# A graph network layer pair on one core: edge products of a quad in two instructions, and the messages' triangle mask read from PSUM

**Trace summary.** One profiled execution on the slowest core, in us unless ns is written; L12 is line 12 of the kernel. 1 busy time (PEld: TensorE's weight loads), 2 busy tenths in 40 slices (PEclk: granted clock), 3 DMA queues, 4 the chain that ended last, 5 costly groups with the idle time before them and its releaser, 6 DMA issues. The chain is left out here.

```text
span 8246.9 us, 165889 instructions
## 1 busy us (share of the span) xinstructions
PE 5931.1 (72%) x30417; PEld 3856.0 (47%) x30418; DVE 5338.4 (65%) x19026; ACT 3926.0 (48%) x11530; POOL 5293.9 (64%) x4486
## 2 busy tenths in 40 slices
PE   5056666666666666577768788888788888887998
PEld 4044444444544444333345455555455555554444
DVE  8455555555555555455567777777777777776776
ACT  4022222222222222233357777777777777775333
POOL 0078888888888888722167777777777777775000
PEclk9566666666667667666689999999999999998998
DMA  3267777777777777777778888888788888786000
GB/s 142 61 106 107 107 106 107 107 107 106 107 107 106 107 107 107 93 263 279 269 221 227 224 226 226 228 224 229 221 229 223 228 224 230 223 227 182 28 19 18
DMA packets 1305738, 1331.36 MB, mean 161 GB/s; under 512 B 395583, under 2 KB 1175205, under 8 KB 1290425
## 3 DMA queue, kind: packets, MB, share of 16 engines
q0 software_dynamic: 370640, 628.26, 39.7%
q1 hardware_dynamic: 929504, 671.42, 29.2%
q10 hardware_dynamic: 5124, 27.73, 0.8%
HBM read 885.57 MB, written 441.17 MB: 161 GB/s over the span
## 5 line engine op out<-in xcount | busy, mean ns | idle before, releaser
L863 POOL DMA_INDIRECT arena_n<-tab_dram,idxs x2624 | 2568.0, 979 | 855.3 <-issue 760.6
L807 POOL DMA_INDIRECT lane_dram<-arena_e,idxq x1616 | 2517.8, 1558 | 523.9 <-issue 377.0
L1965 PE MATMUL ps<-arena_n 126*128 126x257 f32 x5234 | 1634.1, 418 | 428.2 <-DVE arena_e L1566 342.9
L1864 PE MATMUL ps<-arena_n,arena_r 128*128 x3232 | 1295.0, 570 | 354.9 <-ACT arena_r L947 353.2
L1965 PEld LDWEIGHTS ps<-arena_n 126*128 126x128 f32 x5234 | 889.9, 198 | 839.7 <-DVE arena_e L1566 479.2
L1864 PEld LDWEIGHTS ps<-arena_n,arena_r 128*128 128x128 f32 x3232 | 887.4, 288 | 627.6 <-issue 452.5
L1032 ACT ACTIVATE junk<-arena_e 128x256 f32<-128x256 f32 x2616 | 1070.4, 413 | 229.4 <-DVE arena_e L1566 224.9
L1858 PE MATMUL ps<-oh 128*128 128x128 f32 x3232 | 664.3, 369 | 712.2 <-DVE oh L1374 641.8
L1630 DVE SCALAR_TENSOR_TENSOR arena_e<-arena_e,rstd,ps 128x256 f32<-128x256 f32 x2608 | 1076.3, 476 | 31.6 <-DVE rstd L1636 29.5
L951 ACT ACTIVATE arena_e<-ps 128x256 f32<-128x256 f32 x1616 | 621.5, 385 | 942.5 <-PE ps L1864 911.6
L1858 PEld LDWEIGHTS ps<-oh 128*128 128x128 f32 x3232 | 572.1, 265 | 932.5 <-DVE oh L1374 840.4
(11 more groups left out here) (316 smaller groups left out, 7834.3 us busy)
## 6 DMA issues: line engine op xcount, KB each, us to landing
arena_n<-m_dram SPq DMA_DIRECT2D x2624, 126.5 KB
arena_e<-src_dram SPq DMA_DIRECT2D x1616, 64.0 KB
m_dram<-arena_e SPq DMA_DIRECT2D x49, 1413.5 KB, 4.9
m_dram<-arena_e SPq DMA_DIRECT2D x49, 1285.0 KB, 4.5
arena_n<-tab_dram,idxs POOLq DMA_INDIRECT x2624
hist_dram<-arena_r SPq DMA_DIRECT2D x163, 253.0 KB
arena_n<-rec_dram SPq DMA_DIRECT2D x1616, 2.0 KB
lane_dram<-arena_e,idxq POOLq DMA_INDIRECT x1616
```

The costliest lines, as they stand in the source:

```text
L807: nc.gpsimd.indirect_dma_start(out=lane_dram, in_=msgs[:, u, j, :], in_offset=None, out_offset=bass.IndirectOffsetOnAxis(ap=idxq[:, u, j:j ...
L863: nc.gpsimd.indirect_dma_start(out=feat[:, u, i, :], out_offset=None, in_=tab_dram, in_offset=bass.IndirectOffsetOnAxis(ap=idxs[:, u, i:i ...
L1864: mm(ps[:, 2 + j, 0:D], oh_t[:, q, j * P:(j + 1) * P], at(x_all, nt[u * G + j], D, MSG), start=True, stop=True).then_inc(m_x, 1)
L1965: mm(ps[:, bank_of(i), 0:HC], prods_t[0:KM, s % 2, j * P:(j + 1) * P], m_ring[0:KM, i, :], start=True, stop=True).then_inc(e_h, 1)
```

**Timings so far.**

- time, median of 3 runs: 8233.84 us (8233.63 to 8239.41)
- profiled execution: 8248.39 us, its span 8246.9 us
- busy, TensorE / weight loads: 5931.1 us (72%) / 3856.0 us (47%)
- busy, VectorE: 5338.4 us (65%)
- busy, ScalarE: 3926.0 us (48%)
- busy, GpSimd: 5293.9 us (64%)
- 700 to 3600 us (messages): GpSimd, VectorE, TensorE busy: 2351.84, 1544.05, 1871.32 us of 2900
- 4400 to 7400 us (edges): GpSimd, VectorE, TensorE busy: 2287.30, 2299.36, 2431.14 us of 3000

**Task.**

```python
# layer 0: messages, summed by edge_row
msgs = edge_val[:, None] * x[edge_col]
agg = jax.ops.segment_sum(msgs, edge_row, num_segments=N_NODES)
x = _layernorm(x + relu(agg @ W.T))
# layer 1: per edge, the products of two 20-wide projections, through Wk
npj = relu(layer_norm(node_feats @ Wp + bp, gp, betap))
kron = jnp.einsum('ea,ek->eak', npj[src], npj[dst]).reshape(En, -1)
kron = relu(layer_norm(kron @ Wk + bk, gk, betak))
kron_feat = segment_sum(kron, dst, num_segments=Vn)
# ... edge softmax of logits, context sums, GRU, final projection and norm
```

**Modification.** Two edits, both on VectorE. In the message stage the triangle mask is copied once from SBUF into PSUM (bank 7, its first 128 columns), and the search for equal sources reads it there. In the edge stage the products of a quad (128 x 504 elements in one instruction) are made by two instructions of two tiles each (128 x 252); the semaphore is raised after the second.

```diff
+            earlier_ps = ps[:, 7, 0:P]
...
-                        ins = stt(out=junk[:, j // 2, (j % 2) * P:(j % 2 + 1) * P], in0=src_row[:, u, j * P:(j + 1) * P], scalar=r[:, j, 0:1], in1=earlier_of,
+                        ins = stt(out=junk[:, j // 2, (j % 2) * P:(j % 2 + 1) * P], in0=src_row[:, u, j * P:(j + 1) * P], scalar=r[:, j, 0:1], in1=earlier_ps,
                                   op0=ALU.is_equal, op1=ALU.mult, accum_out=again[:, j:j + 1])
...
+            dve.wait_ge(act_steps, 1)
+            step(nc.vector.tensor_copy(earlier_ps, earlier_of))
             held = step.done
             prepare_messages(0)
...
-                tt(prods[:, s % 2, :].rearrange("p (j n a) -> p j n a", j=G, n=BN),
-                   feat[:, u, s * G:(s + 1) * G, PS0:PS0 + KA].unsqueeze(2).broadcast_to([P, G, BN, KA]),
-                   oh[:, u, s * P:(s + 1) * P].rearrange("p (j y) -> p j y", j=G)[:, :, s * BN:(s + 1) * BN]
-                   .unsqueeze(3).broadcast_to([P, G, BN, KA]), ALU.mult).then_inc(e_a, 1)
+                out = prods[:, s % 2, :].rearrange("p (j n a) -> p j n a", j=G, n=BN)
+                own_oh = oh[:, u, s * P:(s + 1) * P].rearrange("p (j y) -> p j y", j=G)[:, :, s * BN:(s + 1) * BN]
+                for lo in range(0, G, G // 2):
+                    ins = tt(out[:, lo:lo + G // 2],
+                             feat[:, u, s * G + lo:s * G + lo + G // 2, PS0:PS0 + KA].unsqueeze(2)
+                             .broadcast_to([P, G // 2, BN, KA]),
+                             own_oh[:, lo:lo + G // 2].unsqueeze(3).broadcast_to([P, G // 2, BN, KA]), ALU.mult)
+                ins.then_inc(e_a, 1)
```

**Estimate beforehand.** The prediction took GpSimd's indirect DMAs to bound both stages, and subtracted 22 us for the messages and 32 us for the gathers from 8234 us, giving 8180 us, between 8145 and 8222 us.

**Outcome.** Run time stayed within half a per cent, down by 0.43%.

The changed kernel takes 8203.26 us (median of 6 runs, 8201.74 to 8209.69) against 8236.98 us for the kernel before in the same comparison: a ratio of 0.9957, 95% interval 0.9946 to 0.9967, so 27 to 44 us less (34 us between the medians). Timed again later on another chip it took 8183.43 us against 8228.04 us, 0.9946 (0.9932 to 0.9960).

What follows compares the result with a forecast made beforehand.

Steps and rivals of the forecast that it cites:

- GpSimd's DMAs bound both stages: Message and edge stages: GpSimd's indirect DMAs set the end, so nearly every nanosecond added to one counts; VectorE has slack.
- VectorE instructions with two SBUF inputs hold GpSimd up: Both stages: such instructions delay GpSimd's access to SBUF, costing 76 us over all gathers and 29 us over all messages.
- The messages give back about 22 us: Message stage: with the mask in PSUM the search has one SBUF input, returning about 22 of 29 us.
- The gathers give back half of their holds, 32 us: Edge stage: two shorter product instructions leave GpSimd a gap, returning about half of the gathers' 76 us, say 32 us.
- VectorE pays for the second instruction in idle time, and all of the saving reaches the end: Edge stage: one more VectorE instruction per quad, 656 in all, costs only idle time; 22 and 32 us come off fully.
- The way to a slower time: Edge stage: each product instruction holds GpSimd once, gathers' 76 us double, about 8288 us; chance of slower 0.06.

**Why the range held, and the two terms of the sum did not.**

The main cause of the gain is the split of the products. With the split alone, the mask left in SBUF, the kernel was 46 us faster on one chip and 41 us on another, where the whole change was 45 us faster; with the mask alone it was 9 us faster (2 to 16). The split shortens GpSimd's gathers, from 979 to 958 ns on average with the split alone, because VectorE's products hold them up less. The forecast was 54 us and 8180 us; the measured gain was 34 us, to 8203 us, inside the range of 8145 to 8222 us. That it came this near is in part luck: one term of the sum was too large and the other too small, and of the 71.5 us by which the DMAs became shorter in the profile, some 33 us did not reach the end. Step by step:

**GpSimd's DMAs bound both stages.** This held for the kernel before. Its line of message DMAs and its line of gathers each fill their stage with work and with idle time, most of it a fixed 0.3 us of issue, and when they got shorter, so did the stages, by 15.6 and 42.5 us. For the changed kernel it holds less: in the first of its two profiles the gathers waited 58 us for TensorE, where it had been 26 us (27 us in the second).

**VectorE instructions with two SBUF inputs hold GpSimd up.** This held. In the kernel before, 291 gathers between 4200 and 7400 us were longer than 0.95 us by just what was left of a quad's products 0.13 us after the gather began, to 0.05 us. (The prediction took the whole rest of the instruction for the hold; of a search that had 0.40 us left when the message DMA began, the DMA lost 0.27 us.) The Trainium skill (SBUF — State Buffer, "Who interferes with whom") says that a VectorE instruction with two SBUF inputs contends with a GpSimd instruction that reads SBUF; the trace agrees. For the search the inputs decide: of the message DMAs between 900 and 3300 us in whose first 0.1 us a search began, all 36 were held in the kernel before, and none of the 36 in the two profiles of the changed kernel, whose search is of the same size but reads the mask from PSUM. In all, a search held 122 of these DMAs before and none after.

For the products, that the number of inputs alone decides was not shown: when they were replaced by one instruction of the same 128 x 504 elements with one SBUF input, it ran in 418 ns instead of 682 ns and still held up 60 gathers that began while it ran. The same section of the Trainium skill says that a tensor_scalar can enter a mode that takes both ports, and that whichever engine comes first keeps the pair for its whole instruction. The run agrees that the hold goes both ways: 114 of the 656 one-input products took over 0.5 us instead of 0.42 us, and each of them had begun 0.52 to 0.76 us after a gather. For the whole instruction it does not agree: 200 products that began in the first 0.4 us of a gather were not long, and did not hold it either.

**The messages give back about 22 us.** This term was too large. The mask alone gave 9 us. The term was priced from the mean of one trace, 1558 ns against 1540 ns, which is 29 us. But the median message took 1543 ns, and the 141 message DMAs of that trace that were held while a search ran lost 18 us. In the two profiles of the split alone, which has the same message stage with the mask in SBUF, the messages took 1548 and 1550 ns, and such holds cost 4 and 7 us. So less is lost there on other executions, and less can be had back.

**The gathers give back half of their holds, 32 us.** This term was too small, and for a reason that the prediction lacked. With the split alone the gathers took 53 and 52 us less in two profiles, and the kernel was 46 and 41 us faster. A gather that met the products (began 0.05 to 0.55 us after them) lost 0.251 us on average before and 0.147 us after, 41% less, about as reckoned. But the gathers that met them also fell, from 290 to 161 between 4200 and 7400 us. Had only the hold shrunk, 290 x 0.147 = 43 us would have been lost there; it was 24 us, against 73 us before. The two effects are worth 30 and 19 us. In its second profile the changed kernel had 199 such gathers and lost 33 us, so the second effect varies from one execution to the next.

Why fewer meet is seen but not proved. In the kernel before, VectorE often waited for the gathered rows before it made a quad's products, which ties the start of the products to the gathers:

```profile
L1555 DVE TENSOR_TENSOR arena_n<-arena_n,oh 128x504 f32<-128x504 f32 x656 | 447.4, 682 | 220.9 <-DMA arena_n<-tab_dram,idxs 147.0
```

That wait was 147 us before, 164 us with the mask alone and 106 us with the products in four parts, and those three kernels had 290, 316 and 264 gathers that met the products. In the changed kernel (two profiles) and with the split alone (two profiles) it was 26 to 59 us, and there were 161 to 199. It fits that later gathers make VectorE wait for them, and that the wait brings the next products onto the next gathers. No run set one of the two without the other.

**VectorE pays for the second instruction in idle time, and all of the saving reaches the end.** This step failed in part; the prediction had no term for it. The gathers became 52.5 us shorter, but the stage gave 42.5 us, and 16.3 us came back between the last gather and the end. The products cost VectorE 44.8 us more, and the other engines' loop now runs close to the limit: before, the last products began 4.8 us after the last gather, and in the changed kernel 22.9 us. This differs between executions: the second profile of the changed kernel has 14.2 us, and only about 1 us came back at its end; the two profiles of the split alone have 8.0 and 18.0 us. With the one-input instruction the distance was 23.5 us, and the kernel took 8185 us, no less than the 8180 us of the split alone on that chip, though its gathers took 13 us less. Which engine sets the pace of that loop was not tested.

**The way to a slower time**, one hold for each of the two instructions, did not come: most held gathers (101 of 124) waited once, to the end of the pair. With the products in four instructions, though, the gathers that met them were held 0.304 us each, by one longer block and not by several holds, and the kernel was as slow as before (ratio 1.0001).

**What to carry to other kernels.**

Where GpSimd's indirect DMAs bound a stage, look at the spread of their durations, not at the mean alone: a tail that ends with a VectorE instruction shows what holds them. Cutting that instruction in two can pay, and cutting it in four need not: here the two halves gave 41 to 46 us and the four parts nothing, since most gathers that met the four parts waited to the end of the last. Price such holds by counting the DMAs that are held, and from more than one profile, because how often they meet depends on the rhythm of the loop, and that moves with the change itself.

**What the runs showed of the hardware that was not expected.**

VectorE instructions that follow each other at once let GpSimd in only sometimes: of 161 gathers that met the two halves, 90 waited to the end of the second, and of 264 that met four parts, 146 waited to the end of the last. The moment matters too. What a DMA lost was what was left of a two-input instruction 0.13 us after the DMA's start, and an instruction that began later in the DMA hardly held it: in the kernel before, searches that began 0.2 to 0.3 us into a message DMA held none of 62, and products that began 0.4 to 0.8 us into a gather held 2 of 123. One-input products that began there held 101 gathers of 229. The hold goes both ways: a one-input product of 0.41 us took 0.61 us when a gather had begun 0.58 us before it.
